# Scratch copies in another layout: band pieces of 8 KB, broadcast pieces of 2 KB, stores by quarters of the partitions

**Profile.** One profiled execution on the slowest core, in us unless ns is written; L12 is line 12 of the kernel. 1 busy time (PEld: TensorE's weight loads), 2 busy tenths in 40 slices (PEclk: granted clock), 3 DMA queues, 4 the chain that ended last, 5 costly groups with the idle time before them and its releaser, 6 DMA issues.

```text
span 267.4 us, 8573 instructions
## 1 busy us (share of the span) xinstructions
PE 241.7 (90%) x3244; PEld 186.4 (70%) x3244; DVE 195.0 (73%) x650; ACT 145.4 (54%) x364; POOL 63.8 (24%) x122
## 2 busy tenths in 40 slices
PE   6898699799899979995989899799999978999993
PEld 2773377587688557772868686586777966898893
DVE  1777869546947887785299887949786767779474
ACT  2276826782435558352625984382562578756451
POOL 4452103300505441032075300518101120001000
PEclk9799889999999999997999999999999999999999
DMA  7975979677893769195709656592760000000000
GB/s 208 334 194 143 294 186 254 157 232 211 262 234 107 173 192 223 46 230 136 203 14 243 174 162 152 149 233 72 178 152 4 2 0 2 2 0 1 2 21 20
DMA packets 32239, 37.46 MB, mean 140 GB/s; under 512 B 4424, under 2 KB 18256, under 8 KB 32208
## 3 DMA queue, kind: packets, MB, share of 16 engines
q1 hardware_dynamic: 30128, 35.99, 52.1%
q10 hardware_dynamic: 2080, 1.05, 1.4%
HBM read 32.34 MB, written 4.69 MB: 138 GB/s over the span
## 4 chain that ended last, share of the span: by engine, by line
PE 71%; DVE 12%; issue 7%; ACT 4%; DMA 2%; POOL 2%; DVEq 0%; SPq 0%; ACTq 0%; POOLq 0%
PE pO L890 18%; PE pS L875 17%; PE pO L1081 5%; PE pS L1067 5%; PE pO L1067 5%; PE pO L855 4%; PE pM L932 4%; DVE PT L1277 3%; DMA VEC<-vec_dram 2%; DVE SM L1260 2%; ACT SM L614 2%; PE pM L966 1%; PE pM L855 1%; PE pO L824 1%; PE pO L864 1%
## 5 line engine op out<-in xcount | busy, mean ns | idle before, releaser
L875 PE MATMUL pS<-cnT,QK 128*128 128x512 f32 x128 | 64.7, 628 | 6.1 <-DVE mrow L1260 4.4
L890 PEld LDWEIGHTS pO<-PT,NCB 32*128 32x128 f32 x2048 | 59.8, 188 | 8.6 <-issue 8.3
L890 PE MATMUL pO<-PT,NCB 32*128 32x128 f32 x2048 | 63.3, 275 | 1.3 <-issue 1.1
L1260 DVE CUSTOM_DVE_ANT_0 SM<-pS,MB 128x512 f32<-128x512 f32 x64 | 42.6, 687 | 19.4 <-PE pS L875 18.0
L614 ACT ACTIVATE SM<-SM,negm 128x512 f32<-128x512 f32 x64 | 45.2, 708 | 0.0
L875 PEld LDWEIGHTS pS<-cnT,QK 128*128 128x128 f32 x128 | 22.1, 193 | 27.3 <-issue 17.6
L1277 DVE STREAM_TRANSPOSE PT<-SM 128x512 f32<-128x512 f32 x64 | 40.2, 682 | 1.1 <-ACT SM L614 1.1
L623 ACT ACTIVATE NC<-CTX,cnm,crs 128x128 f32 (+1 forms) x56 | 23.0, 485 | 14.1 <-POOL cnm L487 14.1
L122 POOL TENSOR_SCALAR cn_v<-cmv 128x8 f32<-128x8 f32 (+1 forms) x9 | 2.2, 247 | 69.8 <-DVE cmv L1216 66.3
L1309 DVE TENSOR_TENSOR AC<-pO,RS 128x512 f32<-128x512 f32 x16 | 10.8, 674 | 7.2 <-PE pO L890 3.5
L612 ACT ACTIVATE pn<-snm 128x4 f32<-128x4 f32 x16 | 3.3, 206 | 20.4 <-DVE snm L1268 20.4
(11 more groups left out here) (206 smaller groups left out, 391.2 us busy)
## 6 DMA issues: line engine op xcount, KB each, us to landing
NCB<-bands_dram SPq DMA_DIRECT2D x64, 256.0 KB, 4.6
bands_dram<-NC SPq DMA_DIRECT2D x16, 256.0 KB, 5.6
RS<-rinv_dram SPq DMA_DIRECT2D x14, 256.0 KB, 6.2
CTX<-ctx_in_dram SPq DMA_DIRECT2D x3, 1024.0 KB, 10.2
MK<-mask_dram SPq DMA_DIRECT2D x4, 256.0 KB, 8.4
CTX<-w_dram SPq DMA_DIRECT2D x4, 256.0 KB, 6.3
WqT<-wqT_dram ACTq DMA_DIRECT2D x1, 512.0 KB, 4.8
WkT<-wkT_dram ACTq DMA_DIRECT2D x1, 512.0 KB, 7.8
```

Of the source, the lines that this page charges most:

```text
L875: pe.matmul(pS[q % 2][:, :], QK[:, k, 4 * q:4 * q + 4, :].rearrange("p h i -> p (h i)"), cnT[:, k % 2, :], start=True, stop=True).then_inc ...
L890: ins = pe.matmul(pO[:, a, 0:P], NCB[N * a:N * a + N, k % 2, pb, t, :], PT[N * a:N * a + N, k % 2, :, m:m + N], start=(pb == 0 and t == 0) ...
L1260: dve.tensor_tensor_reduce(SM[:, k % 2, q, :], pS[q % 2][:, :], MB[:, k % 2, :], 1.0, -BIG, ALU.add, ALU.max, mrow[:, k, q:q + 1]).then_in ...
```

**Starting point.**

| what | value |
|---|---|
| median of 3 runs | 269.43 us |
| profiled execution: own time, span | 269.29 us, 267.4 us |
| TensorE (PE) busy | 241.7 us, 90% |
| VectorE (DVE) busy | 195.0 us, 73% |
| ScalarE (ACT) busy | 145.4 us, 54% |
| chain that ended last | PE 71%, DVE 12%, issue 7%, ACT 4%, DMA 2% |
| hardware DMA queue q1 | 30,128 packets, 35.99 MB, 52.1% of 16 engines |
| all packets | 32,239; 4,424 under 512 B, 18,256 under 2 KB, 32,208 under 8 KB |
| highest rate in one of 40 slices | 334 GB/s, in the second slice |

**Task.**

```python
q = xn @ Wq                                        # xn: [16, 32, 128], normalized
k, v = jnp.split(cn @ Wkv, 2, axis=-1)             # cn: [16, 512, 128], normalized
sim = jnp.einsum('bhid,bhjd->bhij', q * scale, k)  # with a null key in front
attn = jax.nn.softmax(sim, axis=-1)
out = jnp.einsum('bhij,bhjd->bhid', attn, v)       # with a null value in front
out = out.transpose(0, 2, 1, 3).reshape(b, n, h * d) @ Wo
```

**Modification.** The scratch of the context becomes [2, 32, 4, 512], so that the four quarters of one band row lie side by side: a band load is 32 pieces of 8 KB where it was 128 of 2 KB. The scratch of the inverse sums keeps only the 4 used rows of each 32, contiguous: the broadcast is 128 pieces of 2 KB where it was 512 of 512 B. Both stores are issued as four DMAs, one for each quarter of the partitions, where each was one; the waits count 64 where they counted 16.

```diff
-        bands_dram = nc.dram_tensor("bands_dram", [2, P, T * C], F32, kind="Internal").ap()
-        rinv_dram = nc.dram_tensor("rinv_dram", [2, P, N], F32, kind="Internal").ap()
+        bands_dram = nc.dram_tensor("bands_dram", [2, N, 4, T * C], F32, kind="Internal").ap()
+        rinv_dram = nc.dram_tensor("rinv_dram", [2, 4, HG * N], F32, kind="Internal").ap()
...
-                sp.dma_start(rinv_dram[b % 2], RT[:, N * (b % GB):N * (b % GB) + N]).then_inc(rinv_kept, 16)
+                for a in range(4):
+                    sp.dma_start(rinv_dram[b % 2, a].rearrange("(q i) -> q i", q=HG),
+                                 RT[N * a:N * a + HG, N * (b % GB):N * (b % GB) + N]).then_inc(rinv_kept, 16)
...
-                sp.wait_ge(rinv_kept, 16 * b + 16)
+                sp.wait_ge(rinv_kept, 64 * b + 64)
...
-                sp.dma_start(RS[:, b % 2, :].rearrange("p (a x) -> p a x", a=4),
-                             rinv_dram[b % 2].rearrange("(a r) i -> a r i", a=4)[:, 0:HG, :]
-                             .rearrange("a q i -> a (q i)").unsqueeze(0)
-                             .broadcast_to([P, 4, HG * N])).then_inc(rs_landed[b % 2], 16)
+                sp.dma_start(RS[:, b % 2, :], rinv_dram[b % 2].rearrange("a x -> (a x)").unsqueeze(0)
+                             .broadcast_to([P, 4 * HG * N])).then_inc(rs_landed[b % 2], 16)
...
-                sp.dma_start(bands_dram[b % 2], NC[:, b % GB, :, :].rearrange("p t c -> p (t c)")).then_inc(ctx_kept, 16)
+                for g in range(4):
+                    sp.dma_start(bands_dram[b % 2, :, g, :],
+                                 NC[N * g:N * g + N, b % GB, :, :].rearrange("p t c -> p (t c)")).then_inc(ctx_kept, 16)
...
-                sp.wait_ge(ctx_kept, 16 * b + 16)
+                sp.wait_ge(ctx_kept, 64 * b + 64)
...
-                    sp.dma_start(NCB[N * a:N * a + N, b % 2, :, :, :].rearrange("j g t c -> j g (t c)"),
-                                 bands_dram[b % 2].rearrange("(g j) x -> j g x", g=4)).then_inc(bands_ready[b % 2], 16)
+                    sp.dma_start(NCB[N * a:N * a + N, b % 2, :, :, :].rearrange("j g t c -> j (g t c)"),
+                                 bands_dram[b % 2].rearrange("j g x -> j (g x)")).then_inc(bands_ready[b % 2], 16)
...
-                    dve.wait_ge(rinv_kept, (b - GB) * 16 + 16)
+                    dve.wait_ge(rinv_kept, (b - GB) * 64 + 64)
```

**After the run.** Run time went down by 2.4%.

The changed kernel is faster: 262.76 us (median of ten runs, 261.95 to 264.1) against 270.69 us for the kernel before, measured beside it (267.43 to 273.84), ratio 0.9756 with a 95% interval of 0.9716 to 0.9797. The forecast was 268.4 us with a range from 264.8 us.

A forecast was written before the change was run, and what follows sets the result against it. The prediction took TensorE as the bound (busy 90% of the span); the broadcast's gain and issue delay nearly cancel, with about 1 us of AC's 3.5 us wait won, giving 268.4 us, range 264.8 to 272.5.

The forecast's parts named there:

- the scratch traffic reaches the chain in one place only: At AC's multiplication by the broadcast inverse sums, which waited 3.5 us; the most faster transfers could give back, about 3.5 us.
- Gain and delay of the broadcast nearly cancel: Broadcast issued 2.1 us later with 0.8 us slack, needing 1.3 us faster landing; about 1 us of the 3.5 won.
- At the rate of the best slice: Hardware queue's transfers: at 334 GB/s instead of about 258 while busy, a batch's 1.5 MB would save about 1.3 us.
- The way to the other side: Larger pieces move no faster, some ten batches wait 0.5 us more each: about 274 us; slower by over 1%, chance 0.19.
- The delay that was priced: On the issuing queue, three more stores each of inverse sums (0.33 us) and context (0.38 us) put the broadcast 2.1 us later.

**Why the prediction was wrong.**

**The main cause.** TensorE stands still for less time where its own instructions come late, and one fall of its clock goes with that. The change took 5.9 us out of the first pass of the loop over batches 4 to 11 (batches 4 to 7), where TensorE's instructions are fetched while the transfers run. Of the changed kernel there are two traces, and the second has its falls of the clock at the start where the trace before has them. Between these two, 65.18 us became 59.25 from the fifth to the tenth transpose of the inverse sums (the step of VectorE that starts a batch's scratch traffic), while the whole span shrank by 5.3 us. In the second pass, with nearly the same transfers, the two are equal to 0.01 us (45.60 and 45.59); there the trace before shows no packet of that instruction queue until the last 1.2 us. Where most of it comes out is seen at one place: before, TensorE stopped in the midst of 32 matmuls that wait for nobody, a 16 KB packet of instructions started 1.20 us later, behind the bands and the broadcast of that step, and 3.50 us were lost; then the clock was granted at 1.2 GHz for 3.4 us, which cost another 1.70. In the first trace of the changed kernel the packet starts 0.77 us before TensorE stops, in the second 0.93 us; 1.60 us are lost in either, and the clock stays at 2.4 GHz. Another pause, of 1.68 us, went. The two pauses and the clock add up to 5.3 of the 5.9 us. That these packets are TensorE's is inferred: every one of 21 such pauses in eight traces of this kernel and its variants ended 1.2 to 1.5 us behind the end of one.

The Trainium skill's page "Runtime: NRT & Kernel Launch" (Instruction fetch mechanics) says that instructions come in blocks of 16 KiB over a DMA queue of the sequencer's own, with a cost that is "mostly hidden". The trace agrees on the block (a packet of 16 KB); on the cost it agrees for most of them, as only 3 of the 20 packets in the trace before have behind them a pause of TensorE of over 0.3 us that the profile calls "issue", but these three took 1.12, 1.68 and 3.50 us.

**The step that failed: the scratch traffic reaches the chain in one place only, so at most about 3.5 us can come back.** The place was AC, VectorE's multiplication of the products by the broadcast inverse sums, and its wait for that broadcast. The traffic reaches TensorE by a second way, the fetching of its instructions, and the prediction has no term for that. The row was there to be read: the timeline of the kernel before has a pause of 3.50 us, ended by "issue", on matmuls that wait for nobody. The gain also did not come from AC's wait: with AC waiting 4.5 and 1.4 us in the two traces of the changed kernel, the trace with the shorter wait is the longer one by 1 us, and with the bands' half of the change alone AC waited 6.8 us and the kernel still took 0.9745 of the time before.

**Gain and delay of the broadcast nearly cancel.** This held, by the medians. It is issued 2.25 us later behind its store (median 5.06 against 2.81 us, 2.1 forecast), lands 1.6 us faster (4.6 against 6.2, 1.3 forecast), and is there 9.80 us after its store, where it was 9.46.

**At the rate of the best slice a batch's transfers save about 1.3 us.** The bands do not speed up: the four loads of a batch land 1.18 us apart in pieces of 2 KB and 1.20 us apart in pieces of 8 KB (medians). What speeds up is the broadcast, from issue to landing.

**The way to the other side: if the pieces move no faster, some ten waits of 0.5 us make it 274 us.** The run nearest to that case has only the stores by quarters, with the small pieces left: 274.82 us, ratio 1.0114. The broadcast then lands 11.3 us after its store where before it was 9.46. The delay that was priced is real, but it does not come as ten small waits: AC waits 7.6 us in two places, for the first batch and behind the loop, and the second of these (3.73 us) holds TensorE up for 2.59 us, with a fall of the clock behind it, and the part behind the loop takes 87.89 us for 83.60. That the time came near 274 us is luck in part. With the larger pieces the broadcast is there at 9.80 us, and this loss does not show.

**What is settled, and what is open.** Either half alone gives as much as both, as far as the intervals tell: with the bands' half alone the ratio is 0.9745, with the inverse sums' half alone 0.9715, with both 0.9734 to 0.9756. That the transfers hold the instruction packets back, and that this costs time, is supported by a kernel that has nothing of the change and only keeps the experts' weights out of the first pass: 267.23 against 273.82 us, ratio 0.9822, its pauses 0.59 and 1.75 us for 1.68 and 3.50; its second pass, with all those weights in it, takes 45.68 us, hardly more than the 45.60 before. With that done the change is worth 3.3 us by the medians (4.2 by the ratios) where it was worth 6.6 by the ratio of 0.9756; with four runs each that difference is not clear of noise.

Which part lets a given packet through is not settled. At the long pause the packet starts 1.20 us after TensorE has stopped in the kernel before, 0.08 us after with the inverse sums' half alone, and 0.63 to 1.50 us ahead in every trace that has the context's stores by quarters, in pieces of either size, although these stores alone make the kernel slower; but it is 0.70 us ahead, too, where only the weights are moved. With the inverse sums' half alone the stretch from the fifth to the tenth transpose is only 2.2 us shorter than before, so most of that half's gain has no place in its trace. The falls of the clock are the smaller part: at nearly the same mean granted clock (0.987 and 0.985) the kernel before took 267.94 to 271.79 us and the changed one 263.88. And the kernel before has one trace only, of a run of 269.29 us, while its runs go from 267.43 to 278.21 us; what the longer ones lose besides was not traced.

**What to carry to other kernels.**

A pause that the profile puts down to "issue" is to be set beside the kernel's waits first: with the stores by quarters alone, such a pause of 2.59 us was a matmul waiting for VectorE, which waited for the broadcast. If the matmuls have nothing to wait for, it is to be set beside the instruction packets of the DMA view: if one lands just ahead of the resumption, the pause is probably one of fetching, and keeping bulk loads out of code that runs for the first time, or draining the queues sooner, may shorten it. A bound on what faster transfers can give has to count those pauses, and the fall of the clock behind them, beside the waits for data. A loop that fetches on its first pass and not on its second is a ready control: what a change does on both is its direct effect, and what it does on the first alone points to the fetching, as far as work and transfers of the two passes are the same.

**What the runs showed of the hardware.**

- In every trace of this kernel but that with the stores by quarters alone, the second pass of the loop takes 45.59 to 45.68 us; nearly all differences lie outside it. In the trace before no packet of the instruction queue with the 16 KB packets (q8) starts between 128 and 182 us, where the view lists one queue alone:

```profile
q1 hardware_dynamic: 7535, 8.70, 63.5%
```

- TensorE resumed 1.2 to 1.5 us after the end of a 16 KB packet at each of the 21 pauses of 0.3 us or more, between 60 and 125 us of the eight traces, that the profile puts down to "issue" (at the two pauses of 3.50 and 1.68 us before: 1.37 and 1.34 us).
- Loads of 256 KB to 32 partitions land 1.2 us apart in the median (about 220 GB/s) in pieces of 2 KB and of 8 KB alike. In the 1.2 us behind the bands of the step ahead of the long pause, where the context's store, the broadcast and weights drain, the hardware queue kept 64.7% of the 16 engines busy in the kernel before, with a broadcast in pieces of 512 B (118.4 to 119.6 us, 185 GB/s), and 99.1% in the changed one, in pieces of 2 KB (116.3 to 117.5 us, 364 GB/s).
- A fall of the granted clock to 0.50 lasts 3.4 us in the records, but for those at the very end of a trace. At the long pause it came behind 3.50, 2.58 and in one trace 1.75 us of idleness, and did not come behind 1.09, 1.60 and, in two other traces, 1.75 us.
